# A state-space stage that starts its scan loop with one chunk ready and does the other chunks' preparation inside the loop

## The diff under test

- Ahead of the loop only chunk 0 goes through convolution, x_proj, dt and softplus (and chunk 1 through its convolution). For a later chunk these steps stand between the units of the chunk before it, on TensorE, ScalarE and VectorE, with two banks of PSUM (`SIDE_A`, `SIDE_B`); so does z.
- All C rows come by DMA in groups of four, as the B rows do. VectorE's read-out reads its C row from SBUF; TensorE spreads no rows.
- GpSimd reads out 5 units of 16 in the first three chunks and 4 in the last (it was 4 of 16), and the last unit is VectorE's.
- `delta` and `du` are kept for two chunks only; the first layer norm's plain result is formed by ScalarE in the loop. Weights are waited for one by one and no longer all together.

```diff
-SHARE = 4
+POOLED = [(2, 5, 8, 11, 14)] * (NCH - 1) + [(2, 6, 10, 13)]
...
-        Cs = [sb(f"cs{i}", [P, CH]) for i in range(2)]
+        Cs = [sb(f"cs{i}", [P, BG, CH]) for i in range(CRING)]
...
-        pC = [psum(f"pc{i}", [P, CH]) for i in range(2)]
+        side = [psum(f"side{i}", [P, CH]) for i in range(2)]
...
+        def row_of(ring, p, m):
+            return ring[p][:, m % BG, :].unsqueeze(1).to_broadcast([P, DH, CH])
...
+                sp.dma_start(Cs[p % CRING][:], brows[c, DS + g * BG:DS + (g + 1) * BG, :].unsqueeze(0)
+                             .to_broadcast([P, BG, CH])).then_inc(c_loaded[p % CRING], 16)
...
             for m, c, n in units():
...
+                pool.tensor_tensor(dBu[m % SRING][:], du[:, c % 2], row_of(Bs, p % BRING, m), ALU.mult
                                    ).then_inc(dBu_ready, 1)
                 if m > 1 and on_pool(m - 2):
                     read_out(m - 2)
-            read_out(UN - 1)
+                if n == 14 and c + 1 < NCH:
+                    delta_u(c + 1)
...
                 x.then_inc(dA_ready, 1)
+                more = c + 1 < NCH
+                if n == 1 and more:
+                    u_part(c + 1, SIDE_A)
+                if n in (2, 3, 13, 14):
+                    act.wait_ge(centre_ready, 1)
+                    first_norm(c * TPC + (2, 3, 13, 14).index(n))
+                if n == 5 and more:
+                    rows_part(c + 1, SIDE_A)
+                if n == 7 and more:
+                    act.wait_ge(dBu_ready, DS * c)
+                    size(c + 1, 0, SIDE_B)
+                    raw(c + 1, 0, SIDE_B)
+                if n == 8 and more:
+                    size(c + 1, 1, SIDE_A)
+                    raw(c + 1, 1, SIDE_A)
+                if n == 9 and more:
+                    e_part(c + 1)
+                if n == 10 and more:
+                    ln_part(c + 1)
+                if n == 12:
+                    z_part(c)
...
+            def lose(c):
+                dve.wait_ge(e_ready, c + 1)
+                if c:
+                    dve.wait_ge(delta_ready, c)
+                step(v.tensor_scalar(lost[:], du[:, c % 2], 1.0, -1.0, ALU.add, ALU.add))
+            def keep(c):
+                step.wait()
+                step(v.tensor_tensor(lost[:], du[:, c % 2], lost[:], ALU.subtract))
+            def add_logs(c):
+                dve.wait_ge(ln_ready, c + 1)
+                step.wait()
+                step(v.tensor_tensor(lost[:], logs[:], lost[:], ALU.add))
+            def finish(c):
+                dve.wait_ge(raw_ready, DH * (c + 1))
+                step.wait()
+                v.tensor_tensor(delta[:, c % 2], delta[:, c % 2], lost[:], ALU.add).then_inc(delta_ready, 1)
...
             def read_out(m):
-                j = dve_unit(m)
+                p = m // BG
                 dve.wait_ge(h_ready, m + 1)
-                dve.wait_ge(c_psum, j + 1)
+                dve.wait_ge(c_loaded[p % CRING], 16 * (p // CRING + 1))
                 if m >= HRING:
                     dve.wait_ge(hC_used, m - HRING + 1)
-                v.tensor_tensor(hC[m % HRING][:], hst[m % SRING][:], pC[j % 2][:].unsqueeze(1).to_broadcast([P, DH, CH]),
-                                ALU.mult).then_inc(hC_ready, 1)
+                v.tensor_tensor(hC[m % HRING][:], hst[m % SRING][:], row_of(Cs, p % CRING, m), ALU.mult
+                                ).then_inc(hC_ready, 1)
...
                     gated(c - 1)
+                if c + 1 < NCH:
+                    if n == 8:
+                        lose(c + 1)
+                    if n == 9:
+                        keep(c + 1)
+                    if n == 10:
+                        add_logs(c + 1)
+                    if n == 11:
+                        finish(c + 1)
+                if c + 2 < NCH:
+                    if n == 12:
+                        convolve(c + 2, DC - 1, SIDE_B)
+                    if n == 13:
+                        convolve(c + 2, 0, SIDE_B)
+                    if n == 14:
+                        convolve(c + 2, 1, SIDE_B)
+                        convolve(c + 2, 2, SIDE_B)
...
-            broadcast(0, 0, 0)
             for m, c, n in units():
-                if m + 1 < UN and not on_pool(m + 1):
-                    broadcast(m + 1, (m + 1) // DS, (m + 1) % DS)
                 add(m, c, n)
+                more = c + 1 < NCH
+                if n == 1 and more:
+                    dbc(c + 1, SIDE_A)
+                if n == 4 and more:
+                    pe.wait_ge(dt_ready, c + 2)
+                    dl(c + 1, 0, SIDE_B)
+                    dl(c + 1, 1, SIDE_A)
...
```

More of the change, by code:

```diff
@@ L1407, in mamba @@
         hP = sb("hp", [P, NB, PAD + S])
-        U, SZ, delta, du = (sb(n, [P, DH, TOK]) for n in ("u", "sz", "delta", "du"))
-        dtT = sb("dtT", [DR, TOK])
-        Brow = sb("brow", [2 * DS, TOK])
+        U, SZ = (sb(n, [P, DH, TOK]) for n in ("u", "sz"))
+        delta, du = (sb(n, [P, 2, DH, CH]) for n in ("delta", "du"))
+        lost, logs = sb("lost", [P, DH, CH]), sb("logs", [P, DH, CH])
+        dtT = sb("dtT", [DR, 2, CH])
+        rowsBC = sb("rows_bc", [BCR, 2, CH])
         Bs = [sb(f"bs{i}", [P, BG, CH]) for i in range(BRING)]
-        Cs = [sb(f"cs{i}", [P, CH]) for i in range(2)]
+        Cs = [sb(f"cs{i}", [P, BG, CH]) for i in range(CRING)]
         dBu = [sb(f"dbu{i}", [P, DH, CH]) for i in range(SRING)]
@@ L1415, in mamba @@
         hC = [sb(f"hc{i}", [P, DH, CH]) for i in range(HRING)]
-        logs = (hC[0][:], hC[1][:], gT[:, 0:DH], gT[:, DH:2 * DH])
         acc = [psum(f"acc{h}", [P, CH]) for h in range(DH)]
-        pC = [psum(f"pc{i}", [P, CH]) for i in range(2)]
+        side = [psum(f"side{i}", [P, CH]) for i in range(2)]
         dA = [psum(f"da{i}", [P, DH, 2, S]) for i in range(2)]
-        bank = ([x[:] for x in (*acc, *pC)]
+        bank = ([x[:] for x in (*acc, *side)]
                 + [x[:, h].rearrange("p b t -> p (b t)") for x in dA for h in range(DH)])
-        lost = [x[:].rearrange("p h b t -> p h (b t)") for x in dA]
+        SIDE_A, SIDE_B = bank[2], bank[3]
         vecs = {"g": 0, "b": 1, "sq_b": 2, "srw_b": 3, "scale": 4, "conv_b": 6, "dt_b": 8, "D": 10}
@@ L1442, in mamba @@
         negA_ready = sem("negA_ready")
-        c_psum, rows_ready = sem("c_psum"), sem("rows_ready")
         rows_out = [sem(f"rows_out{c}") for c in range(NCH)]
         b_loaded = [sem(f"b_loaded{i}") for i in range(BRING)]
-        c_loaded, pool_hC_ready = [sem(f"c_loaded{i}") for i in range(2)], sem("pool_hC_ready")
+        c_loaded, pool_hC_ready = [sem(f"c_loaded{i}") for i in range(CRING)], sem("pool_hC_ready")
         dA_ready, dBu_ready, h_ready, hC_ready, hC_used = (
@@ L1459, in units, with pool_units, dve_units @@
                 yield m, m // DS, m % DS
-        ZE = DH * NCH // 2
-        z_bank = [1, 4, 5, 6, 0, 1, 2, 3]
         def on_pool(m):
-            return m % SHARE == SHARE - 1
-        def dve_unit(m):
-            return m - m // SHARE
+            return m % DS in POOLED[m // DS]
+        def pool_units(m):
+            return sum(on_pool(k) for k in range(m))
+        def dve_units(m):
+            return m - pool_units(m)
         def wait_read_out(eng, m):
             if on_pool(m):
-                eng.wait_ge(pool_hC_ready, m // SHARE + 1)
+                eng.wait_ge(pool_hC_ready, pool_units(m) + 1)
@@ L1475, in wait_read_out, with tokens @@
             else:
[L1476 to L1486, removed]
+                eng.wait_ge(hC_ready, dve_units(m) + 1)
+        def tokens(c):
+            return slice(c * CH, (c + 1) * CH)
+        def row_of(ring, p, m):
+            return ring[p][:, m % BG, :].unsqueeze(1).to_broadcast([P, DH, CH])
@@ L1488, in _ @@
         @block.sync
         def _(sp):
-            for dst, src in ((sq, "sq_w"), (srw, "srw_w"), (win, "in_proj_w"), (wdt, "dt_w")):
-                sp.dma_start(dst[:], io[src]).then_inc(loaded, 16)
+            sp.dma_start(sq[:], io["sq_w"]).then_inc(sq_loaded, 16)
+            sp.dma_start(wconv[:], io["conv_wT"][:, 0:P].unsqueeze(0).to_broadcast([P, DC, P])).then_inc(conv_loaded, 16)
+            sp.dma_start(win[:], io["in_proj_w"]).then_inc(conv_loaded, 16)
+            sp.dma_start(taps[:], io["conv_w"][P:DI]).then_inc(conv_loaded, 16)
@@ L1507, in spread_b @@
                     sp.wait_ge(dBu_ready, BG * (p - BRING + 1))
-                sp.dma_start(Bs[p % BRING][:], brows[g * BG:(g + 1) * BG, c * CH:(c + 1) * CH].unsqueeze(0)
-                             .to_broadcast([P, BG, CH])).then_inc(b_loaded[p % BRING], 16)
+                sp.dma_start(Bs[p % BRING][:], brows[c, g * BG:(g + 1) * BG, :].unsqueeze(0).to_broadcast([P, BG, CH])
+                             ).then_inc(b_loaded[p % BRING], 16)
             def spread_c(p):
[L1512 to L1519, removed]
+                c, g = p // (DS // BG), p % (DS // BG)
+                if p >= CRING:
+                    last = BG * (p - CRING + 1)
```

(271 more changed lines are left out.)

154 lines of the change are left out of this document (53 added, 101 removed).

## What the kernel has to compute

```python
def _mamba(h, ...):
    u, z = jnp.split(h @ in_proj_w, 2, axis=-1)             # 256 channels each
    u = jax.nn.silu(_causal_dwconv(u, conv_w, conv_b))      # 4 taps
    dt, Bm, Cm = jnp.split(u @ x_proj_w, [8, 8 + 16], axis=-1)
    delta = jax.nn.softplus(dt @ dt_w + dt_b)
    A = -jnp.exp(A_log)                                     # 256 x 16
    dA = jnp.exp(jnp.einsum('bld,dn->bldn', delta, A))
    dBu = jnp.einsum('bld,bln,bld->bldn', delta, Bm, u)
    # scan over the 256 tokens of a sequence: hst = dA_t * hst + dBu_t;  y_t = sum over n of hst * C_t
    y = ys + u * D
    return (y * jax.nn.silu(z)) @ out_proj_w

h = _layernorm(x, ln_g, ln_b)
h = h + (h @ sq_w + sq_b)
y = _mamba(h, ...)
y = y * (y @ srw_w + srw_b)
return residual + res_scale * y
```

## Baseline

| | |
|---|---|
| median of 3 runs | 975.22 us |
| the profiled execution | 975.41 us |
| its span in the trace | 973.4 us |
| VectorE busy over the span | 631.1 us (65%) |
| GpSimd busy over the span | 567.0 us (58%) |
| ScalarE busy over the span | 351.2 us (36%) |
| TensorE (matmul) busy over the span | 771.3 us (79%) |

### Its profile

How to read it: one execution, slowest core, us unless ns; L and a number is a source line. 1 busy time by engine, 2 the same in 40 slices (tenths; PEclk the granted TensorE clock), 3 DMA queues, 4 the chain that set the end, 5 groups by cost and what they waited for, 6 DMA issues and landing times. The chain is left out here.

```text
span 973.4 us, 12307 instructions
## 1 busy us (share of the span) xinstructions
PE 771.3 (79%) x4172; PEld 492.2 (51%) x4172; DVE 631.1 (65%) x1186; ACT 351.2 (36%) x619; POOL 567.0 (58%) x481
## 2 busy tenths in 40 slices
PE   5688899467459999899581993989898985699993
PEld 3244455243159998799481331323232322458992
DVE  5588788689923332232167569999999987642335
ACT  4356577323113332233100365444434420122323
POOL 3886622333356777777654006999999961461333
PEclk9689999879869999999895986999999998599997
DMA  2968496090026877774181140443554100375923
GB/s 67 192 141 181 103 234 276 10 350 1 22 49 251 248 258 229 250 262 155 54 324 36 36 126 6 102 108 108 108 108 108 64 2 0 136 272 189 304 89 87
DMA packets 68738, 137.46 MB, mean 141 GB/s; under 512 B 13063, under 2 KB 40877, under 8 KB 66500
## 3 DMA queue, kind: packets, MB, share of 16 engines
q1 hardware_dynamic: 58468, 123.12, 42.0%
q0 software_dynamic: 7616, 13.21, 5.6%
q10 hardware_dynamic: 2592, 0.34, 0.2%
HBM read 111.23 MB, written 27.83 MB: 143 GB/s over the span
## 5 line engine op out<-in xcount | busy, mean ns | idle before, releaser
L1576 POOL TENSOR_TENSOR m_dbu<-m_du,m_bs 128x1024 f32<-128x1024 f32 x64 | 148.7, 2348 | 2.6 <-DVE m_h L1760 2.6
L1920 PE MATMUL m_acc<-m_hc,identity 128*128 128x512 f32 x256 | 127.8, 623 | 25.2 <-DVE m_hc L1771 25.0
L1760 DVE TENSOR_TENSOR_SCAN m_h<-m_da,m_dbu 128x1024 f32<-128x1024 f32 x64 | 144.2, 2272 | 0.4 <-ACT m_da L1650 0.4
L1192 DVE TENSOR_TENSOR e_a<-e_px,e_silu 128x480 f32<-128x480 f32 x64 | 42.1, 658 | 138.9 <-ACT e_silu L1145 138.9
L1650 ACT ACTIVATE m_da<-m_delta,m_nega 128x510 f32<-128x510 f32 x128 | 83.0, 680 | 109.7 <-DVE m_h L1760 109.7
L1081 POOL DMA_INDIRECT e_g<-expert_rows,row_table x80 | 76.8, 960 | 41.5 <-issue 23.5
L484 DVE TENSOR_REDUCE a_mx<-a_s 128x2 f32<-128x512 f32 x128 | 84.3, 688 | 24.2 <-PE a_s L595 22.0
L1920 PEld LDWEIGHTS m_acc<-m_hc,identity 128*128 128x128 f32 x256 | 44.2, 191 | 105.4 <-DVE m_hc L1771 57.8
L1096 POOL DMA_INDIRECT pick_results<-e_out,row_table x80 | 79.3, 991 | 26.9 <-issue 23.4
L434 ACT ACTIVATE a_pt<-a_s 128x512 f32<-128x512 f32 x128 | 73.2, 598 | 40.6 <-PE a_s L608 39.0
L1145 ACT ACTIVATE e_silu<-e_px 128x480 f32<-128x480 f32 x64 | 36.5, 570 | 110.4 <-PE e_px L1292 110.4
(11 more groups left out here) (346 smaller groups left out, 1423.3 us busy)
## 6 DMA issues: line engine op xcount, KB each, us to landing
w<-in_w1T_dram SPq DMA_DIRECT2D x16, 1536.0 KB, 12.6
s_w<-in_wts_dram SPq DMA_DIRECT2D x22, 768.0 KB, 5.1
m_bs<-state_inputs SPq DMA_DIRECT2D x16, 1024.0 KB, 8.1
w<-in_w2T_dram SPq DMA_DIRECT2D x16, 768.0 KB, 14.1
pick_results<-a_zero SPq DMA_DIRECT2D x16, 512.0 KB, 10.0
e_z<-pick_results SPq DMA_DIRECT2D x16, 512.0 KB, 10.7
a_bounce<-a_part SPq DMA_DIRECT2D x8, 768.0 KB, 5.0
m_cs<-state_inputs SPq DMA_DIRECT2D x16, 256.0 KB, 3.3
```

Of the source, the lines that this page charges most:

```text
L1576: pool.tensor_tensor(dBu[m % SRING][:], du[:, :, c * CH:(c + 1) * CH], row, ALU.mult).then_inc(dBu_ready, 1)
L1760: v.tensor_tensor_scan(hst[m % SRING][:].rearrange("p h t -> p (h t)"), dA[m % 2][:].rearrange("p h b t -> p (h b t)"), dBu[m % SRING][:]. ...
L1920: x = pe.matmul(acc[h][:], ident[:], hC[m % HRING][:, h, :], start=False, stop=(n == DS - 1))
```

## Timing with the edit

Change in run time: +1.2%.

| | before | after |
|---|---|---|
| median | 975.26 us (4 runs, 974.91 to 975.88) | 988.71 us (4 runs, 983.08 to 990.35) |
| ratio, 95% interval | | 1.0119 [1.0078, 1.0159] |
| the profiled execution | 975.41 us | 990.35 us |
| its span | 973.4 us | 988.6 us |
| VectorE busy over the span | 631.1 us (65%) | 649.8 us (66%) |

The profiled execution of the kernel after is the slowest of its four, 1.6 us above their median; the traces differ by 15.2 us where the medians differ by 13.45.

A forecast was written before the change was run, and what follows sets the result against it. VectorE and GpSimd were taken to bound the 64-unit loop. Taking turns costs 60 us more there, against 48 saved ahead of it and 1 at its end: 11 us slower, 986 us, range 963 to 1003.

The forecast's parts named there:

- one meeting in an earlier stage of the trace: Ahead of the loop: VectorE's residual sum took 1.23 us instead of 0.71 beside GpSimd's pair sum, read as waiting in turn.
- The sum: Loop: 189 us of products, pooled read-outs and delta products plus 63 of read-outs and softplus steps, together 252 us.
- The margin of 7 us: Loop: imperfect overlap and activation tables were taken to raise 252 us to 259.
- 12 softplus steps: Loop, VectorE: counted at 1.1 us each, with 45 read-outs making 63 us.
- The head's size: Ahead of the loop: only chunk 0's chain stays, so the first scan starts at 554 us, 48 us earlier.
- its chain: Ahead of the loop, chunk 0: norm, transposes, convolution, x_proj, dt, Abs, Exp, Ln, two VectorE sums of 1.23 us, two GpSimd products.
- 1 us saved at the loop's end: End of the loop: 1 us less, set against 60 us more in the loop and 48 saved ahead of it.
- The way to the other side: Loop: operands interleave without loss, growth some 21 us from VectorE's softplus and convolution, time about 950 us; chance of faster 0.27.

## Afterwards

### Why the prediction was right

It said 986 us, slower, in a range of 963 to 1003; 988.71 us was measured. The main cause of the outcome is the place of one operand: VectorE's read-out multiplied an SBUF tile with a C row in PSUM, and the change put that row into SBUF, where GpSimd reads both of its operands. From then on the two engines take turns: the loop grew from 198.9 to 249.4 us, more than the 40.9 us that the shorter head saved, and without the moved work the place of the row alone made 37.7 us of loop (234.1 with it in SBUF, 196.4 in PSUM).

- **The direction and its cause.** The prediction held that a VectorE instruction with two SBUF operands and a GpSimd instruction wait for each other, from one meeting in an earlier stage of the trace (a VectorE sum of 1.23 us instead of 0.71 beside GpSimd). The runs showed it. With the C row moved to SBUF alone, in the kernel before, the time rose from 980.1 to 1013.49 us (a ratio of 1.0359) and the loop from 198.9 to 233.9 us. With the same transfers and C in PSUM it did not move (979.96 us, 1.0003). Without the moved work, the changed kernel took 973.22 us with C in SBUF and 934.26 with C in PSUM. The Trainium skill (SBUF — State Buffer, Who interferes with whom) says that VectorE's second SBUF input comes through a read interface that it shares with GpSimd; the traces agree, with products of 3.32 to 3.36 us for 2.35 where a read-out of 1.19 us goes first.

- **The loop's size.** The sum took the turns one after another: 86 GpSimd instructions at 2.2 us and 57 of VectorE's at 1.1 us make 252 us, and 259 with imperfect overlap and the loading of activation tables. Measured: 249.4 us, of which GpSimd was busy, waits for its turn included, for 247. The margin of 7 us was not needed: in the rows of the loop that were read the pair runs in lock-step, with the scan beside GpSimd's product and the next two-operand instruction starting as it ends. The sum was a little too large in one more place: of its 12 softplus steps on VectorE, three have one SBUF operand and took 0.66 us and not 1.1. The moved work is part of those turns, and taken by itself was worth 15.3 us of loop (249.4 with it, 234.1 without). The other 35 of the 50.5 us are the read-outs: 37.7 for the place of their row, less 2.5 by which the loop without moved work and with C in PSUM, at 196.4 us, is shorter than that of the kernel before.

- **The head's size was off by 8 us, a mis-sized term.** The prediction had the first scan at 554 us, 48 earlier than 601.7; it started at 561.5, 40 earlier. The rows of the kernel after say where most of the 8 us went (start us, duration us, instruction):

```profile
530.75 2.04 PE L1860 MATMUL m_side<-m_gt,m_sq 128*128 128x512 f32 x2 [1.18 <-ACT m_gt L1579]
...
533.85 2.04 PE L1864 MATMUL m_da<-m_hp,m_win 128*128 128x512 f32 x2 [0.20 <-DVE m_hp L1691]
...
539.42 1.02 PE L1860 MATMUL m_side<-m_gt,m_sq 128*128 128x512 f32 x2
...
553.13 1.23 DVE L1731 TENSOR_TENSOR m_delta<-m_delta,m_lost 128x1024 f32<-128x1024 f32 x1
...
554.44 2.36 POOL L1539 TENSOR_TENSOR m_du<-m_delta,m_u 128x1024 f32<-128x1024 f32 x1 [4.36 <-DVE m_delta L1731]
...
556.49 0.80 DVE L1702 TENSOR_SCALAR m_u<-m_side,m_taps,m_vec 128x512 f32<-128x512 f32 x1
...
556.87 6.96 POOL L1559 TENSOR_TENSOR m_dbu<-m_du,m_bs 128x1024 f32<-128x1024 f32 x3
557.33 2.31 DVE L1706 SCALAR_TENSOR_TENSOR m_u<-m_side,m_taps,m_u 128x506 f32<-128x506 f32 x3
...
559.56 2.01 DVE L1769 SCALAR_TENSOR_TENSOR m_centre<-m_ln_mean_var,m_ln_rstd 128x16 f32<-128x16 f32 x1
```

  Delta of chunk 0 was complete at 554.4 us, about when the prediction had the scan, though its chain still held two GpSimd products of 2.35 us behind delta: delta came some 5 us late. Of these, 2 us stand in the first rows: TensorE's first wide pairs took 2.04 us each, at a granted clock of 0.50 (1.2 GHz) when TensorE had done no more than four transposes in this stage, and a pair took 1.02 at 539.42, at 1.00 (2.4 GHz). The other 3 us can't be assigned, since the prediction gives no duration for some of its steps. Another 2.3 us came behind delta. The scan's first product was there at about 559.2, but VectorE was convolving chunk 1 (3.2 us) and then formed the small `centre` tile, which stands ahead of the first scan in its queue. That one has 16 elements a partition and took 2.01 us, until the next GpSimd product ended: two SBUF operands again. The prediction's chain had neither step.

- **Two errors cancelled.** The head saved 8 us less and the loop grew by 10 us less than forecast (50.5 against 60). That the total came within 3 us of the forecast is luck to that extent; the direction and its cause are not. The prediction counted 1 us saved at the loop's end; there it was 2.45 us more: the last three read-outs end within 2.3 us of each other (808.6 to 810.9), and TensorE, which had waited for them, added up the three in 7.11 us at a mean granted clock of 0.76 (start us, duration us, instruction):

```profile
808.66 7.11 PE L1919 MATMUL m_acc<-m_hc,identity 128*128 128x512 f32 x12 [2.52 <-POOL m_hc L1547]
```

  Before, its last eight matmuls took 3.70 us at 1.00. The next stage's 2.45 us more are not the change's doing as far as the runs tell: the kernel before took 143.35 us there and the changed one 145.8, but in the experiments' series the two kernels built on the kernel before took 145.3 and 146.0, and the two built on the changed kernel 145.3 and 145.5. Whether chip or run makes that difference was not tested.

- **The way to the other side did not come.** By it the operands would interleave without loss and the time fall to about 950 us. In no run did they. What would reach that time is the other place for the row: the head saves 41 us, and with C in PSUM the loop without the moved work takes 196.4 us. The changed kernel with its moved work and C in PSUM, by an estimate 988.7 - 37.7 or some 951 us, was not tried, since the moved work holds the two banks of PSUM that the rows would need.

### What to carry to other kernels

Before an operand of VectorE goes from PSUM to SBUF, look at what GpSimd reads at that time: two engines that are each nearly full in a loop can't both be, once their instructions take turns. Count such a loop as the sum of the two engines' two-operand instructions, not as the longer of the two. The profile shows it as longer instructions with no wait beside them, so compare durations of the same shape, the minimum against the median and the maximum, before reading busy shares.

### What the runs showed of the hardware beyond that

- A short instruction waits its turn too: the one of VectorE with 128x16 elements took 2.01 us beside a GpSimd product of 2.35, and 1.10 and 1.08 us in the two kernels without the moved work, where it started later into a product. All three times it ended within 0.04 us of that product's end. So, as far as these rows tell, a turn lasts a whole instruction.
- VectorE's one-operand sums of this loop (128x1024, SBUF to SBUF, with two constants) took 0.66 us, about half of a two-operand sum's 1.19 to 1.23. GpSimd's read-outs that started 0.06 and 0.04 us behind one took 2.80 and 2.81 us and not 2.35, so GpSimd waited for that form too, at less cost.
- TensorE's mean granted clock over the loop was 0.98 of the upper level (2.4 GHz) in the kernel before and in the changed kernel without moved work and with C in PSUM, and 0.88 to 0.90 in the three with C in SBUF, where it had no rows to spread and waited longer between sums. It had slack in those three, with 143 to 173 us busy of 234 to 249.
